# A two-layer graph network whose last experts finish their rows in the slots and scatter them to the output

## The diff under test

The rows of `X` grow from 256 to 260 columns: the last four hold the row's scale and shift of the normalisation, its gate value, and its number plus one. The unnormalised rows are scattered to the slots, so that what an expert loads has all of these beside the row. ScalarE normalises the expert's rows (`slot_row`), VectorE adds the output's bias while it evicts PSUM, multiplies by the gate, replaces values that aren't finite and adds the row itself, and GpSimd scatters the finished tiles, four for each expert, to `out` by the row's number. `X` is stored to `out` ahead of that, for rows that no expert took. The rows' buffer is threefold instead of double, the loops over the experts are unrolled, and the copy of the normalised rows to `acc` is left out in the second layer.

```diff
+XW = D + 4
+C_RS, C_NM, C_PRB, C_ID = D, D + 1, D + 2, D + 3
...
-        xb1 = [XN[:, 0:ST, :], Kb[:, 0:ST, :]]
+        xb1 = [b.rearrange("p (t f) -> p t f", f=XW) for b in (flat3(XN)[:, 0:ST * XW], flat3(Kb)[:, 0:ST * XW],
+                                                                 Vb[:].rearrange("p j a f -> p (j a f)")[:, 0:ST * XW])]
+        xn1 = TE[:, 0:ST * D].rearrange("p (t f) -> p t f", f=D)
         xb1T = xT[:, :, 0:ST * P]
         y1 = Wk[:, 0:ST, :]
+        high = Hs[:, 0:ST, :]
+        low = acc[:, MT * CAP:MT * CAP + ST * D].rearrange("p (t f) -> p t f", f=D)
+        unfit = acc[:, MT * CAP + ST * D:MT * CAP + 2 * ST * D].rearrange("p (t f) -> p t f", f=D)
-        b21 = lng[0:1, 0:2, :]
+        b21 = lng[:, 0:2, :]
...
-                        sp.dma_start(b21[:, s, :], a["b2"][bass.ds(e, 1), :]).then_inc(f_in[s], 16)
-
-                    def load_x(e, s):
-                        sp.dma_start(xb1[s][:, 0:ST - 1, :], slots[1][bass.ds(e * CAP, (ST - 1) * P), :].rearrange("(t p) f -> p t f", p=P)).then_inc(f_in[s], 16)
-                        sp.dma_start(xb1[s][0:STAIL, ST - 1, :], slots[1][bass.ds(e * CAP + (ST - 1) * P, STAIL), :]).then_inc(f_in[s], 16)
-
+                        sp.dma_start(b21[:, s, :], a["b2"][bass.ds(e, 1), :].to_broadcast([P, D])).then_inc(f_in[s], 16)
+
+                    def load_x(e):
+                        b = xb1[e % 3]
+                        sp.dma_start(b[:, 0:ST - 1, :], slots[1][e * CAP:e * CAP + (ST - 1) * P, :].rearrange("(t p) f -> p t f", p=P)).then_inc(fx_in[e % 3], 16)
+                        sp.dma_start(b[0:STAIL, ST - 1, :], slots[1][e * CAP + (ST - 1) * P:(e + 1) * CAP, :]).then_inc(fx_in[e % 3], 16)
 
                     sp.wait_ge(S["routed"], 2)
                     load_w(0, 0)
+                    for c in range(NC):
+                        n = CT - 1 if c == NC - 1 else CT
+                        sp.dma_start(out[c * CN:c * CN + n * P, :].rearrange("(j p) f -> p j f", p=P), X[:, c * CT:c * CT + n, 0:D]).then_inc(S["out_stored"], 16)
+                    sp.dma_start(out[(NT - 1) * P:N, :], X[0:TAIL, NT - 1, 0:D]).then_inc(S["out_stored"], 16)
                     sp.wait_ge(S["scattered"], 32 * NT)
...
+                    load_x(0)
+                    load_x(1)
+                    load_w(1, 1)
+                    for e in range(E1 - 2):
+                        sp.wait_ge(S["f_final"], e)
+                        load_x(e + 2)
+                        sp.wait_ge(S["f_y_written"], e + 2)
+                        load_w(e + 2, e % 2)
             sp.wait_ge(S["out_stored"], 16 * (NC + 1))
+            sp.wait_ge(S["out_placed"], 16 * E1 * ST)
...
+            gp.iota(X[:, :, C_ID], pattern=[[P, NT]], base=1, channel_multiplier=1, allow_small_or_imprecise_dtypes=True).then_inc(S["ids_placed"], 1)
+            gp.memset(prb, 0.0).then_inc(S["ids_placed"], 1)
...
-                gp.wait_ge(S["r_rows_copied"], NC * (L + 1))
                 gp.wait_ge(S["zeroed"], 16 * 2 * (NC - 1))
+                if L == 0:
+                    gp.wait_ge(S["r_rows_copied"], NC)
+                else:
+                    gp.wait_ge(S["ids_placed"], 2)
                 for t in range(NT):
-                    gp.indirect_dma_start(slots[L], bass.IndirectOffsetOnAxis(ap=sidx[:, t:t + 1], axis=0), XALL[:, t, :], None,
+                    gp.indirect_dma_start(slots[L], bass.IndirectOffsetOnAxis(ap=sidx[:, t:t + 1], axis=0), XALL[:, t, :] if L == 0 else X[:, t, :], None,
                                           bounds_check=slots[L].shape[0] - 1, oob_is_err=False).then_inc(S["scattered"], 16)
 
                 if L == 0:
                     for h in range(2):
                         gp.wait_ge(e_put[h], 16 * (NB0 // TURN0) + 16)
+                    for t in range(NT):
+                        gp.indirect_dma_start(YB[:, t, :], None, yslots, bass.IndirectOffsetOnAxis(ap=gidx[:, t:t + 1], axis=0)).then_inc(back[t // CT], 16)
                 else:
-                    gp.wait_ge(S["f_y_stored"], 32 * E1 + 16)
-                for t in range(NT):
-                    gp.indirect_dma_start((YB, XALL)[L][:, t, :], None, yslots[L], bass.IndirectOffsetOnAxis(ap=gidx[:, t:t + 1], axis=0)).then_inc(back[t // CT], 16)
+                    gp.wait_ge(S["out_stored"], 16 * (NC + 1))
+                    for e in range(E1):
+                        gp.wait_ge(S["f_final"], e + 1)
+                        for t in range(ST):
+                            rws = P if t < ST - 1 else STAIL
+                            gp.indirect_dma_start(out, bass.IndirectOffsetOnAxis(ap=oidx[0:rws, t:t + 1], axis=0), y1[0:rws, t, :], None,
+                                                  bounds_check=N - 1, oob_is_err=False).then_inc(S["out_placed"], 16)
...
-                    ac.activation(acc[:, c * CT * D:(c + 1) * CT * D], XN[:].rearrange("p j f -> p (j f)"), ACT.Copy).then_inc(S["r_rows_copied"], 1)
+                    if L == 0:
+                        ac.activation(acc[:, c * CT * D:(c + 1) * CT * D], XN[:].rearrange("p j f -> p (j f)"), ACT.Copy).then_inc(S["r_rows_copied"], 1)
...
-                    for c in range(NC):
-
-                        ac.wait_ge(back[c], 32 * CT)
-                        for t in range(c * CT, (c + 1) * CT):
-                            ch.link(ac.activation(XALL[:, t, :], XALL[:, t, :], ACT.Copy, scale=rt[:, 4, t:t + 1]))
-                        ch.join()
-                        if c >= 2:
-                            ac.wait_ge(S["x_out"], c - 1)
-                        y = XALL[:, c * CT:(c + 1) * CT, :]
-                        ac.activation(unfit[c % 2], y, ACT.Abs, scale=0.0).then_inc(S["y_scaled"], 1)
+                    def slot_row(e, t):
+                        if t == 0:
+                            ac.wait_ge(fx_in[e % 3], 32 * (e // 3 + 1))
+                            ac.wait_ge(S["f_rows_transposed"], e)
+                        rws = P if t < ST - 1 else STAIL
+                        b = xb1[e % 3]
+                        i = ac.activation(xn1[0:rws, t, :], b[0:rws, t, 0:D], ACT.Identity, scale=b[0:rws, t, C_RS:C_RS + 1], bias=b[0:rws, t, C_NM:C_NM + 1])
+                        if t == ST - 1:
+                            i.then_inc(S["f_normed"], 1)
+
+                    def misfits(e):
+                        ac.wait_ge(S["f_y_scaled"], e + 1)
+                        ac.activation(unfit, y1, ACT.Abs, scale=0.0).then_inc(S["f_unfit"], 1)
+
+                    for t in range(ST):
+                        slot_row(0, t)
+                    for e in range(E1):
+                        ac.wait_ge(S["f_rows_transposed"], e + 1)
+                        ac.activation(xb1T[:, :, 0:CAP], ps[:, 0:2 * B].rearrange("p (k n) -> p k n", k=2)[:, :, 0:CAP], ACT.Copy).then_inc(S["f_xT_written"], 1)
+                        for m in range(MT):
+                            ac.wait_ge(S["f_hidden_in_psum"], e * MT + (m + 1))
+                            ac.activation(h1[:, m, :], ps[:, (2 + m % 4) * B:(2 + m % 4) * B + CAP], ACT.Relu, bias=b11[:, e * MT + m:e * MT + m + 1]).then_inc(S["f_hidden_written"], 1)
+                            if m == 1 and e:
+                                misfits(e - 1)
+                            if 2 <= m < 2 + ST and e + 1 < E1:
+                                slot_row(e + 1, m - 2)
+                    misfits(E1 - 1)
...
-                    with v.Fori(0, E1 // 2) as i2:
-                        for s in range(2):
-                            e = i2 * 2 + s
-                            held("f_y_stored", (e * 2 + 1) * 16)
-                            held("f_y_in_psum", e + 1)
-                            v.tensor_copy(y1.rearrange("p s f -> p (s f)")[:, 0:(ST - 1) * D], ps[:, 6 * B:6 * B + (ST - 1) * D])
-                            v.tensor_copy(y1[0:STAIL, ST - 1, :], ps[0:STAIL, 6 * B + (ST - 1) * D:8 * B]).then_inc(S["f_y_written"], 1)
-                    for c in range(NC):
-
-                        v.wait_ge(S["y_scaled"], c + 1)
-                        y = XALL[:, c * CT:(c + 1) * CT, :]
-                        ch.link(v.tensor_scalar(Wk[:], y, 0.0, 1.0e4, ALU.is_gt, ALU.mult))
-                        do(v.tensor_scalar(Hs[:], y, 0.0, -1.0e4, ALU.is_lt, ALU.mult))
-                        do(v.tensor_tensor(flat(Wk), flat(Wk), flat(Hs), ALU.add))
-                        do(v.copy_predicated(y, unfit[c % 2].bitcast(I32), Wk[:]))
-                        v.tensor_tensor(rows(c), rows(c), acc[:, c * CT * D:(c + 1) * CT * D], ALU.add).then_inc(S["x_out"], 1)
+                    for e in range(E1):
+                        s, b = e % 2, xb1[e % 3]
+                        v.wait_ge(S["out_placed"], 16 * ST * e)
+                        v.wait_ge(S["f_y_in_psum"], e + 1)
+                        ch.link(v.tensor_tensor(y1[:, 0:ST - 1, :], ps[:, 6 * B:6 * B + (ST - 1) * D].rearrange("p (t f) -> p t f", f=D),
```

(120 more changed lines are left out.)

18 lines of the change are left out of this document (6 added, 12 removed).

## What the kernel has to compute

```python
def _layernorm(x, axis=-1, eps=1e-05):
    m = jnp.mean(x, axis=axis, keepdims=True)
    v = jnp.var(x, axis=axis, keepdims=True)
    return (x - m) / jnp.sqrt(v + eps)
...
    def _L1_ffn_ref(h, gate_w, gate_b, w1, b1, w2, b2):
        ...
        C = max(1, math.ceil(CAPACITY_FACTOR * T / E))
        x = h.reshape(T, D)
        logits = x @ gate_w + gate_b
        probs = jax.nn.softmax(logits, axis=-1)
        idx = jnp.argmax(probs, axis=-1)
        prb = jnp.take_along_axis(probs, idx[:, None], axis=1)[:, 0]
        one_hot = jax.nn.one_hot(idx, E, dtype=jnp.float32)
        pos = (jnp.cumsum(one_hot, axis=0) * one_hot).sum(-1).astype(jnp.int32) - 1
        kept = pos < C
        pos_safe = jnp.where(kept, pos, C)
        buf = jnp.zeros((E, C, D), dtype=h.dtype).at[idx, pos_safe].set(x, mode='drop')
        hmid = jax.nn.relu(jnp.einsum('ecd,edf->ecf', buf, w1) + b1[:, None, :])
        ybuf = jnp.einsum('ecf,efd->ecd', hmid, w2) + b2[:, None, :]
        pos_g = jnp.minimum(pos, C - 1)
        y_tok = ybuf[idx, pos_g] * (prb * kept)[:, None]
        y = y_tok.reshape(B, L, D)
        y = jnp.nan_to_num(y, nan=0.0, posinf=10000.0, neginf=-10000.0)
        return y
    xn = _layernorm(x, axis=-1)
    x = x + _L0_gnn_ref(...) + _L0_mix_ref(...)[0]
    x = x + _L0_ffn_ref(_layernorm(x, axis=-1)[None], ...)[0]
    xn = _layernorm(x, axis=-1)
    x = x + _L1_gnn_ref(...) + _L1_mix_ref(...)[0]
    x = x + _L1_ffn_ref(_layernorm(x, axis=-1)[None], ...)[0]
    return x
```

## Where the time went without the edit

| | before |
|---|---|
| time, median of 3 runs | 1887.45 us (1885.47 to 1888.49) |
| profiled execution: its own time, its span | 1889.39 us, 1887.6 us |
| TensorE matmul busy | 1361.6 us (72%) |
| VectorE busy | 730.0 us (39%) |
| ScalarE busy | 376.7 us (20%) |
| GpSimd busy | 918.1 us (49%) |
| mean granted TensorE clock | 0.842 of full speed |

### Profiler output for the unedited kernel

The page is one execution under the profiler, slowest core; times in us unless marked ns, Lnnn a source line. Parts: engine busy times, 40 slices in busy tenths (PEclk is TensorE's granted clock), DMA queues, the critical chain, the costliest instruction groups (busy, mean ns, idle before and its releaser), DMA issues.

```text
span 1887.6 us, 22989 instructions
## 1 busy us (share of the span) xinstructions
PE 1361.6 (72%) x5694; PEld 1056.3 (56%) x5695; DVE 730.0 (39%) x1645; ACT 376.7 (20%) x586; POOL 918.1 (49%) x913
## 2 busy tenths in 40 slices
PE   4777878888796762484187878777997817999960
PEld 3656667667675551473155556556775714565640
DVE  7964445445443373012312225555542420000006
ACT  3423322312200050122322110000001501212113
POOL 2137777777777403103577777777772041000014
PEclk8889998989898855676588888988998857999985
DMA  8523333333433201684433443333331022313113
GB/s 296 206 79 114 106 103 111 98 112 98 127 100 103 67 1 45 194 274 150 142 118 117 128 131 114 114 114 100 99 100 43 1 96 76 132 66 131 66 40 118
DMA packets 106572, 209.11 MB, mean 111 GB/s; under 512 B 18273, under 2 KB 68735, under 8 KB 105500
## 3 DMA queue, kind: packets, MB, share of 16 engines
q0 software_dynamic: 42432, 115.47, 21.1%
q1 hardware_dynamic: 64092, 93.10, 14.6%
HBM read 163.21 MB, written 45.74 MB: 111 GB/s over the span
## 4 chain that ended last, share of the span: by engine, by line
PE 34%; POOL 29%; issue 14%; DVE 11%; DMA 3%; ACT 3%; SPq 2%; POOLq 2%; DVEq 1%; ACTq 0%
POOL ring L501 24%; PE ps L1362 8%; PE ps L1544 6%; PE ps L1533 5%; PE ps L1344 2%; POOL slots L523 2%; DVE Wk L973 2%; PE ps L1478 2%; DVE m L970 2%; PE ps L1277 2%; POOL acc L532 1%; PE ps L1245 1%; POOLq L483 1%; PE ps L1458 1%; POOL ring L532 1%
## 5 line engine op out<-in xcount | busy, mean ns | idle before, releaser
L501 POOL DMA_INDIRECT ring<-table,src x784 | 789.2, 1007 | 253.0 <-issue 250.4
L1362 PE MATMUL ps<-ring,oh 128*128 x2336 | 580.4, 410 | 130.6 <-DVE oh L904 87.6
L1362 PEld LDWEIGHTS ps<-ring,oh 128*128 128x128 f32 x2336 | 473.1, 206 | 232.4 <-issue 154.1
L904 DVE TENSOR_TENSOR oh<-iota,dst 128x512 f32 x292 | 198.0, 692 | 435.3 <-PE ps L1362 339.4
L532 POOL DMA_INDIRECT acc<-yslots,gidx x25 | 31.1, 1242 | 274.7 <-DMA yslots<-Wk 267.4
L523 POOL DMA_INDIRECT slots<-acc,sidx x50 | 50.2, 1005 | 201.9 <-DVEq L1203 97.3
L1544 PE MATMUL ps<-ring,acc 128*128 128x256 f32 (+1 forms) x512 | 118.9, 385 | 0.0
L1220 DVE COPY Wk<-ps 128x768 f32<-128x768 f32 x8 | 7.7, 958 | 286.5 <-PE ps L1544 286.5
L1533 PE MATMUL ps<-xT,ring 128*128 128x489 f32 x256 | 109.0, 585 | 1.5 <-ACT xT L768 1.5
L1544 PEld LDWEIGHTS ps<-ring,acc 128*128 128x128 f32 (+1 forms) x512 | 92.3, 185 | 24.4 <-issue 10.8
L1245 PE MATMUL ps<-ident,XN 128*128 128x128 f32 x200 | 36.1, 347 | 92.1 <-ACT XN L577 60.5
(11 more groups left out here) (283 smaller groups left out, 1697.4 us busy)
## 6 DMA issues: line engine op xcount, KB each, us to landing
ring<-w_dram SPq DMA_DIRECT2D x16, 1024.0 KB
ring<-table,src POOLq DMA_INDIRECT x784, 2.8
slots<-acc SPq DMA_DIRECT2D x4, 1792.0 KB, 8.0
xT<-xnT_d SPq DMA_DIRECT2D x10, 640.0 KB
ring<-ew_dram SPq DMA_DIRECT2D x32, 192.5 KB, 2.7
acc<-ew_dram SPq DMA_DIRECT2D x24, 192.5 KB, 2.8
xnT_d<-xT SPq DMA_DIRECT2D x7, 640.0 KB, 3.7
slots<-acc SPq DMA_DIRECT2D x4, 1024.0 KB, 10.6
```

What stands on the lines that cost most here:

```text
L501: gp.indirect_dma_start(ring4[:, g % R, j, 0:D], None, table[L], bass.IndirectOffsetOnAxis(ap=src[:, t:t + 1], axis=0)).then_inc(slot_in[g ...
L904: v.tensor_tensor(oh[:, GH * h:GH * (h + 1), :], iota[:, bass.ds(w128, P)].unsqueeze(1).to_broadcast([P, GH, P]), dst[:, bass.ds(g4 + GH * ...
L1362: i = mm(ps[:, bass.ds(((n + n0) % 2) * B + 6 * B, AP_)], oh[:, j, :], ring[:, bass.ds((g % R) * (GT * AP_) + j * AP_, AP_)], start=j == 0 ...
```

## Timing with the edit

Change in run time: -3.4%.

| | before | after |
|---|---|---|
| median time of four executions | 1887.43 us (1885.47 to 1888.49) | 1825.12 us (1819.09 to 1825.91) |
| ratio, 95% interval | | 0.9664 (0.9642 to 0.9686) |
| profiled execution: its own time, its span | 1889.39 us, 1887.6 us | 1825.91 us, 1824.2 us |

The kernel is 62 us faster, 3.4%. First the head of the page of the kernel after: busy us of each engine, share of the span, instructions.

The account below looks back on a forecast made before the run. TensorE was taken to bound the eight experts, then a serial tail. The last matmul at 1826 - 20 + 3.5 = 1809.5 us plus an 18 us tail gave 1827.5 us; 1828 us predicted, range 1817 to 1843 us.

Parts of the forecast that it names:

- the tail behind the last expert's last matmul: After the last matmul: one expert's chain of 18 us stands where 61.6 us of store, gathers and last chunk stood.
- TensorE bounds the experts, and the finishing of the other seven fits under it: In seven experts: the finishing chain of 18 us fits under the next expert's 28 us on TensorE.
- The feared case: In seven earlier experts: finishing doesn't overlap and holds TensorE, 7 x 18 = 126 us, kernel 1954 us; chance of slower 0.03.
- Without the bias matmul 32 output tiles save 0.63 us each, 20 us: Experts' output tiles on TensorE: 4.28 us apart, 3.65 us of matmuls, the other 0.63 us the bias; 32 tiles save 20 us.
- 2.5 us of normalising in front of the first expert: Before the first expert: four normalisations of about 0.5 us each, 2.5 us with the wait; hidden for the other experts.
- 2 us for the store of X: Beside the scatter to the slots: storing X to the output may hold the first rows back, 2 us allowed.
- One expert's passes 9 us, four scatters 5 us, landing 2.1 us, 2 us to end: After the last matmul: seven VectorE passes with joins, four scatters, their landing and the end make 18 us.
- The last term: At the kernel's end, after the last scatters land: 2 us to end.

## Review

### Why the prediction came near the time, and where two of its terms were off

The forecast was 1828 us and the measured median is 1825.12 us. The main cause of the 62 us is the tail behind the last expert's last matmul: it shrank from 61.7 to 22.8 us, because the store, the 25 gathers and the last chunk's arithmetic and store gave way to one expert's passes and four scatters. The second cause is the bias, which left TensorE: 24.5 us by the experts' periods, 21 us by the median times of kernels that differ in the bias alone. Both were forecast; each was mis-sized, the experts by 8 us one way and the tail by 5 us the other. That the total came within 3 us is in part luck.

- **TensorE bounds the experts, and the finishing of the other seven fits under it.** Held. With the bias put back on TensorE and all the finishing left in place, an expert took 31.02 us, no more than the 31.38 us of before. The feared case, 18 us of finishing in every expert's period, didn't occur.
- **Without the bias matmul 32 output tiles save 0.63 us each, 20 us.** This step failed in size. The experts' stretch fell by 28.2 us. The 0.63 us were read as the gap between the end of a tile's 16 matmul instructions and the next tile's start; but those 16 themselves took 3.65 us behind a bias matmul and 3.50 us without one, so a tile's share was 4.28 - 3.50 = 0.78 us by pitch. Measured by itself, the bias is worth 3.05 us an expert in the old kernel and 3.06 us in the new one, 24.5 us in all. A matmul over one row isn't a small one. In the trace each matmul of the program shows as two instructions; one of the bias matmul's took 422 ns on the mean where one of those over 128 rows took 386 ns, and by pitch the bias matmul added 0.78 us to a tile whose eight other matmuls take 3.50 us, 0.44 us each. The Trainium skill, "TensorE: Matmul & The Clock Gate", section "Why this matters for your kernels", has a single matmul over 32 rows take the same time as over 128. The trace points the same way for one row: 422 ns, not less than the 386 ns.
- **No term for the unrolled loops.** The rest of the 28.2 us is 0.36 us an expert, 2.9 us, in the handovers between ScalarE and TensorE: at the last expert TensorE's first output matmul followed ScalarE's last Relu by 0.29 us before and by 0.04 us after. The waits in the new loops compare with constants and no counting instruction follows them; which part of this counts, no run separated. About 0.7 us more lie in the first expert (15.34 instead of 16.08 us of hidden layer); that took 14.9 to 16.1 us in the six traces and says nothing of the change.
- **2.5 us of normalising in front of the first expert, 2 us for the store of X.** The stretch from the scatter's landing to the first hidden-layer matmul grew by 1.7 us, with 2.08 us of normalising in it. The advance store of X delayed nothing: the scatters beside it kept their pace of 1.29 us, and the last landed in 2.12 us against 2.11 us before.
- **One expert's passes 9 us, four scatters 5 us, landing 2.1 us, 2 us to end.** The passes took 8.2 us, the scatters with the start of the first 5.7 us, and the landing 1.7 us. The last term was wrong in kind: the span ended not 2 us but 7 us after the last landing had been seen. The kernel now ends on GpSimd, and its drain, the instruction with which it enters the closing barrier, ran 8.7 us past its last scatter. An additional store of 640 KB by SyncE at the end cost nothing, and without the last expert's four scatters the kernel ended 8.9 us after the last matmul instead of 22.8 us. In the kernel before, the same drain was over 10 us ahead of the end, behind which the last chunk and its store hid it.

By the prediction's own stretches: the last matmul came at 1801.4 instead of 1809.5 us, the tail took 22.8 instead of 18 us.

### What to carry to other kernels

Read a cost per tile from the pitch of the tiles with and without it, not from the gap that it seems to fill: its neighbours may slow down too. Work that stands behind the last matmul is worth its whole length, and the same work per expert is free where TensorE is busy throughout, as it was here for the seven experts before the last. When a change moves the kernel's last action to another engine, look at the closing barrier: an engine's drain that was hidden may now set the end.

### What the runs showed of the hardware

GpSimd's drain at the program's end lasted 8.1 to 8.7 us beyond its last indirect DMA in all six traces: 8.1 us in the two whose last one was a gather (the kernel before, and the same with the bias alone moved to VectorE), and 8.4 to 8.7 us in the four whose last one was a scatter (the kernel after; with the bias back on TensorE; with the additional store; without the last expert's scatters), whether that time was hidden or not. In the kernel after, the last scatter had been seen to land by 1817.0 us, 1.7 us after its instruction's end, so 7 us of the drain were not its data's transfer; what they were, no run shows.

With the bias moved to VectorE in the old kernel, and nothing else changed, an expert's time fell by 3.05 us, and the double-buffered rows then came up to 0.9 us late for TensorE at three of the seven changes of expert, where before it was one, by 0.3 us. A stage made shorter can use up the slack of the loads beside it.
